# Strip pairs of the closing stage in a mixed order, and small statistics on GpSimd

### What does this kernel compute?

```python
agg = segment_sum(x[col], row, num_segments=n)          # x: nodes after the first layer
deg = segment_sum(ones, row, num_segments=n)
mean = agg / maximum(deg, 1.0)[:, None]
new = mean @ weight + x @ root_weight + bias
x = layernorm(x + new, axis=-1)                          # (v - mean) / sqrt(var + 1e-5)
```

### What was edited?

The pairs of strips go in an order QORD that spreads the heavy ones evenly among the light ones (L L H L H L L H ...), with the short last pair still last. Loads, waits, PSUM banks and stores follow this order. The inverse degrees, the shifted variance, the inverse deviation and the shifted mean of each pair are made by GpSimd, with a power of -1.0 and of -0.5 in place of VectorE's reciprocals and ScalarE's square root. GpSimd, which only loaded r here, now does both.

```diff
+QP = (C + 1) // 2
+QORD = sorted(range(QP - 1), key=lambda q: (q + 0.5) / (EARLY // 2) if q < EARLY // 2 else (q - EARLY // 2 + 1.0) / (QP - 1 - EARLY // 2)) + [QP - 1]
+ORD = [c for q in QORD for c in range(2 * q, min(2 * q + 2, C))]
...
 # sync: loads
-            for c in range(LATE_RING, C):
-                load_late(c)
-                if c == LATE_RING + 3:
+            rest = list(range(EARLY + RING, C))
+            for n in range(LATE_RING, C):
+                load_late(n)
+                while rest and ORD.index(rest[0] - RING) <= n - LATE_RING:
+                    load_last(rest.pop(0))
+                if n == LATE_RING + 3:
                     store_r(LAST[1])
-            for c in range(EARLY + RING, C):
+            for c in rest:
                 load_last(c)
...
 # gpsimd
-            for q in range(QP):
+            def invert(q):
+                n = sub(q)
+                pool.wait_ge(degs_kept, q + 1)
+                reach(pool, o_ready, 4 * (q - 1))
+                nc.gpsimd.tensor_scalar(inv[q % 2][:, 0:n], degs[:, 4 * q:4 * q + n], 1.0, SCALE, ALU.max, ALU.mult).then_inc(inv_max, 1)
+                pool.wait_ge(inv_max, q + 1)
+                nc.gpsimd.tensor_tensor(inv[q % 2][:, 0:n], inv[q % 2][:, 0:n], power[:, 4:4 + n], ALU.pow).then_inc(inv_ready, 1)
+
+            def middle(q):
+                n = sub(q)
+                pool.wait_ge(fstats, 8 * q + 2 * n)
+                reach(pool, out_ready, 4 * (q - 1))
+                nc.gpsimd.tensor_scalar(fstd[q % 2][:, 0:n], fmv[q % 2][:, 0:n, 1], EPS, None, ALU.add).then_inc(fstd_ready, 1)
+                reach(pool, fmid_ready, q)
+                nc.gpsimd.tensor_scalar(less[:, 0:n], fmv[q % 2][:, 0:n, 0], -1.0, None, ALU.mult).then_inc(fless, 1)
+                pool.wait_ge(fstd_ready, q + 1)
+                nc.gpsimd.tensor_tensor(frstd[q % 2][:, 0:n], fstd[q % 2][:, 0:n], power[:, 0:n], ALU.pow).then_inc(frstd_ready, 1)
+                pool.wait_ge(frstd_ready, q + 1)
+                pool.wait_ge(fless, q + 1)
+                nc.gpsimd.tensor_tensor(fmid[q % 2][:, 0:n], less[:, 0:n], frstd[q % 2][:, 0:n], ALU.mult).then_inc(fmid_ready, 1)
...
+            for q in range(3):
                 load_r(q)
+            pool.wait_ge(power_set, 2)
+            for q in range(QP + 1):
+                if q < QP:
+                    invert(q)
+                if q >= 1:
+                    middle(q - 1)
+                    if q + 2 < QP:
+                        load_r(q + 2)
...
 # scalar
             for q in range(QP + 1):
...
                     norm(q - 1)
-                if q < QP:
-                    deviation(q)
                 if q >= 1:
                     store_out(q - 1)
...
 # vector
             def moments(q):
...
+                reach(dve, fmid_ready, q - 1)
                 for x in range(sub(q)):
                     dve.wait_ge(fstats, 8 * q + sub(q))
                     V.bn_aggr(fmv[q % 2][:, x, :], fst[:, x, :]).then_inc(fstats, 1)
...
-            for q in range(QP + 2):
+            for q in range(QP + 1):
                 if q < QP:
                     for c in strips_in(q):
                         add_last(c)
...
-                if 1 <= q <= QP:
-                    count(q - 1)
-                if q >= 2:
-                    spread(q - 2)
-                if 1 <= q <= QP:
-                    invert(q - 1)
-                if q >= 2:
-                    middle(q - 2)
-                if 1 <= q <= QP:
+                if q >= 1:
                     output(q - 1)
                     moments(q - 1)
...
 # tensor
-            def last_unit(c):
-                bank = last_bank[c % 4]
+            def last_unit(n):
+                c, bank = ORD[n], last_bank[n % 4]
```

More of the change, by code:

```diff
@@ L695 @@
 assert STREAMED * 2 == sum(LAST_UNITS.values()) and (EARLY - STREAMED) % 4 == 0 and TWICE[-1] < OPEN - 1
+QP = (C + 1) // 2
+QORD = sorted(range(QP - 1), key=lambda q: (q + 0.5) / (EARLY // 2) if q < EARLY // 2 else (q - EARLY // 2 + 1.0) / (QP - 1 - EARLY // 2)) + [QP - 1]
+ORD = [c for q in QORD for c in range(2 * q, min(2 * q + 2, C))]
+assert EARLY % 2 == 0 and sorted(ORD) == list(range(C))
 def counted(c):
@@ L771, in stream @@
         fstd, frstd, fmid = [[m.sb(f"{x}{k}", [P, 4]) for k in range(2)] for x in ("fstd", "frstd", "fmid")]
-        tiny = m.sb("tiny", [P, 1])
+        tiny, power, less = m.sb("tiny", [P, 1]), m.sb("power", [P, 8]), m.sb("less", [P, 4])
         pse2 = m.ps("pse", 1024)
@@ L811, in stream @@
         fstats, fstd_ready, frstd_ready = m.sem("fstats"), m.sem("fstd_ready"), m.sem("frstd_ready")
-        out_ready, out_stored = m.sem("out_ready"), m.sems("out_stored", 2)
+        out_ready, out_stored, power_set, fless = m.sem("out_ready"), m.sems("out_stored", 2), m.sem("power_set"), m.sem("fless")
         block = ctx.enter_context(nc.Block())
         LAST = [Phase(0, ITER), Phase(0, ITER + 1, 3, PN)]
-        QP = (C + 1) // 2
         def late_in_of(c):
@@ L882, in body, with load_late @@
                     store_r(ph)
-            def load_late(c):
-                sp.wait_ge(strip_done, ITER * C + EARLY + c - LATE_RING + 1)
-                load_strip(sp, LAST[1], c, late[c % LATE_RING], late_in_of(c))
+            def load_late(n):
+                sp.wait_ge(strip_done, ITER * C + EARLY + n - LATE_RING + 1)
+                load_strip(sp, LAST[1], ORD[n], late[n % LATE_RING], late_in_of(n))
             sp.sem_inc(r_stored, 1)
@@ L892, in load_last @@
             def load_last(c):
-                before = c - RING + 1
-                sp.wait_ge(strip_done, ITER * C + (before if before <= EARLY else EARLY + before))
+                before = c - RING
+                sp.wait_ge(strip_done, ITER * C + (before + 1 if before < EARLY else EARLY + ORD.index(before) + 1))
                 load_strip(sp, LAST[0], c, strip[c % RING], strip_in[c % RING])
@@ L925, in load_r @@
                     pool.wait_ge(o_ready, 4 * (q - 2))
+                at = 2 * QORD[q] * LOS
                 for p in (ITER, ITER + 1):
-                    if q == p * PN // (2 * LOS):
+                    if QORD[q] == p * PN // (2 * LOS):
                         pool.wait_ge(r_stored, 16 * (p + 1) + 1)
-                pool.dma_start(rr[q % 3][:, 0:sub(q), :], h.r[2 * q * LOS:(2 * q * LOS + sub(q) * P), :].rearrange("(e p) f -> p e f", p=P)).then_inc(r_in[q % 3], 16)
+                pool.dma_start(rr[q % 3][:, 0:sub(q), :], h.r[at:at + sub(q) * P, :].rearrange("(e p) f -> p e f", p=P)).then_inc(r_in[q % 3], 16)
@@ L936, in _ @@
+            nc.gpsimd.memset(power[:, 0:4], -0.5).then_inc(power_set, 1)
+            nc.gpsimd.memset(power[:, 4:8], -1.0).then_inc(power_set, 1)
+            for q in range(3):
+                load_r(q)
+            pool.wait_ge(power_set, 2)
[6 more added lines that the diff above has]
+                        load_r(q + 2)
         @block.scalar
@@ L1033, in body @@
                     for c in range(LATE_EACH * (k - LATE_FROM), LATE_EACH * (k - LATE_FROM + 1)):
-                        load_strip(act, LAST[1], c, late[c % LATE_RING], late_in_of(c))
+                        load_strip(act, LAST[1], ORD[c], late[c % LATE_RING], late_in_of(c))
             act.sem_inc(xtb_ready, 1)
@@ L1050, in keep_degrees @@
                                made[:, 2 * (q % 2):2 * (q % 2) + n, D:2 * D + 2:D + 1]).then_inc(degs_kept, 1)
[L1052 to L1055, removed]
             def norm(q):
@@ L1067, in store_out @@
                 act.wait_ge(out_ready, 4 * q + n)
-                act.dma_start(h.out[2 * q * LOS:2 * q * LOS + n * P, :].rearrange("(e p) f -> p e f", p=P),
+                act.dma_start(h.out[2 * QORD[q] * LOS:2 * QORD[q] * LOS + n * P, :].rearrange("(e p) f -> p e f", p=P),
                               pair[q % 2][:, 0:n, :]).then_inc(out_stored[q % 2], 16)
@@ L1318, in _, with add_last @@
             add_early(STREAMED + 7, EARLY)
-            def add_last(c):
-                dve.wait_ge(strip_done, ITER * C + EARLY + c + 1)
+            def add_last(n):
+                c = ORD[n]
+                dve.wait_ge(strip_done, ITER * C + EARLY + n + 1)
                 V.tensor_tensor(sums[:, c * LOS:(c + 1) * LOS], sums[:, c * LOS:(c + 1) * LOS],
[L1323 to L1331, removed]
+                                last_bank[n % 4][:, 0:LOS], ALU.add).then_inc(strip_added, 1)
             def output(q):
@@ L1565, in _, with product @@
                 first_part(early_bank[(c - STREAMED) % 4], c, True).then_inc(strip_done, 1)
-            def last_unit(c):
-                bank = last_bank[c % 4]
-                if c == 0:
+            def last_unit(n):
+                c, bank = ORD[n], last_bank[n % 4]
+                if n == 0:
                     pe.wait_ge(z_ready, ITER + 2)
-                if c < 3:
-                    pe.wait_ge(strip_added, ITER * C + EARLY + c - 3)
-                if c == 3:
+                if n < 3:
```

(17 more changed lines are left out.)

### What did one profiled run look like?

How to read it: one execution, slowest core, us unless ns; L and a number is a source line. 1 busy time by engine, 2 the same in 40 slices (tenths; PEclk the granted TensorE clock), 3 DMA queues, 4 the chain that set the end, 5 groups by cost and what they waited for, 6 DMA issues and landing times.

```text
span 5445.9 us, 87214 instructions
## 1 busy us (share of the span) xinstructions
PE 4278.3 (79%) x30238; PEld 3646.2 (67%) x30238; DVE 2817.9 (52%) x7211; ACT 2311.8 (42%) x4231; POOL 3059.7 (56%) x3235
## 2 busy tenths in 40 slices
PE   5566878778878888878888778888788787787887
PEld 5555667666667676767676767676666666676766
DVE  4544545555545555555555555555455555455537
ACT  2344444444444444344444444444444444444424
POOL 4544555555556555565555555555555555555551
PEclk8666898989899898989897989898988898898989
DMA  7233444444445454535454545444444445454546
GB/s 212 80 88 91 125 124 127 120 129 119 130 114 144 111 144 110 142 111 142 111 140 118 133 116 133 120 130 124 124 127 121 128 119 133 115 142 115 138 119 154
DMA packets 1004902, 683.89 MB, mean 126 GB/s; under 512 B 805646, under 2 KB 844940, under 8 KB 1004081
## 3 DMA queue, kind: packets, MB, share of 16 engines
q1 hardware_dynamic: 806699, 289.30, 21.9%
q0 software_dynamic: 104896, 219.42, 14.6%
q10 hardware_dynamic: 92870, 169.50, 10.1%
HBM read 497.94 MB, written 179.87 MB: 124 GB/s over the span
## 4 chain that ended last, share of the span: by engine, by line
PE 38%; another core or an unknown queue 28%; ACT 19%; issue 8%; DVE 4%; DVEq 0%; ACTq 0%
ACT stream_a_sb L1015 14%; PE stream_psa L1410 13%; PE stream_psw L1416 7%; PE stream_pse L1401 7%; PE stream_pse L1393 6%; ACT stream_hid L946 4%; PE stream_psw L1453 1%; PE stream_psw L1454 1%; PE stream_psw L1455 1%; DVE stream_col L1128 1%; PE stream_psw L1494 1%; PE stream_pse L1416 0%; ACT L959 0%; DVE ring L1338 0%
## 5 line engine op out<-in xcount | busy, mean ns | idle before, releaser
L916 POOL DMA_INDIRECT ring<-y,ring x2495 | 2378.8, 953 | 1756.0 <-PE stream_pse L1401 872.4
L1015 ACT CAST stream_a_sb<-stream_psa 98x512 fp8e3<-98x512 f32 x3125 | 1736.5, 589 | 2522.0 <-remote 1652.9
L1410 PE MATMUL stream_psa<-stream_col,stream_row 128*98 128x256 f16 x6250 | 1274.9, 308 | 935.0 <-ACT stream_a_sb L1015 637.5
L1410 PEld LDWEIGHTS stream_psa<-stream_col,stream_row 128*98 128x98 f16 x6250 | 743.6, 139 | 1225.9 <-issue 985.6
L1106 DVE TENSOR_TENSOR ring<-stream_pse,ring 128x384 f32<-128x384 f32 x1000 | 487.0, 487 | 1782.6 <-PE stream_pse L1401 989.8
L1416 PE MATMUL stream_psw<-stream_strip,stream_z 128*128 128x256 fp8e3 x9130 | 1347.2, 280 | 25.9 <-issue 19.9
L1401 PE MATMUL stream_pse<-w1b,ring 128*128 128x128 f32 x6250 | 1132.7, 315 | 96.3 <-issue 78.1
L1401 PEld LDWEIGHTS stream_pse<-w1b,ring 128*128 128x128 f32 x6250 | 957.8, 220 | 152.7 <-issue 116.8
L1128 DVE TENSOR_TENSOR stream_col<-stream_psa,stream_twin 128x1536 f16<-128x1536 f16 x1250 | 1016.0, 815 | 0.1
L1416 PEld LDWEIGHTS stream_psw<-stream_strip,stream_z 128*128 128x128 f16 x9130 | 912.6, 100 | 143.6 <-issue 36.0
L1393 PEld LDWEIGHTS stream_pse<-stream_seg,stream_hid 128*128 128x128 f32 x6250 | 861.1, 216 | 10.5 <-issue 4.9
(11 more groups left out here) (209 smaller groups left out, 1648.8 us busy)
## 6 DMA issues: line engine op xcount, KB each, us to landing
A<-stream_a_sb ACTq DMA_DIRECT2D x625, 245.0 KB
stream_strip<-A SPq DMA_DIRECT2D x1862, 80.0 KB
ring<-in_ea_blocks_dram SPq DMA_DIRECT2D x625, 160.0 KB
ring<-y,ring POOLq DMA_INDIRECT x2500
stream_yg<-y,ring POOLq DMA_INDIRECT x625
prologue_xt<-in_xT_dram SPq DMA_DIRECT2D x14, 448.0 KB
y<-prologue_ysb SPq DMA_DIRECT2D x14, 448.0 KB
out_dram<-stream_hid ACTq DMA_DIRECT2D x24, 256.0 KB, 3.5
```

Source lines behind the costliest of these rows:

```text
L916: nc.gpsimd.indirect_dma_start(out=yg[s.c % YR][:, t, :], out_offset=None, in_=h.y, in_offset=bass.IndirectOffsetOnAxis(ap=idx[s.c // (PH ...
L1015: nc.scalar.copy(a_sb[n % AR][0:RW, j, :], psa[BANK[j]][0:RW, :], saturate=False).then_inc(a_out, 1)
L1410: last = nc.tensor.matmul(psa[BANK[j]][0:RW, e * LOS:(e + 1) * LOS], row1[s.c % 2][:, 2 * j + e, :], col1[s.c % 2][:, 2 * j + e, :], start ...
```

### What were the times without the change?

| what | value |
|---|---|
| time, median of 3 | 4218.32 us (4206.10 to 4218.94) |
| span of the profiled execution, its own time | 5445.9 us |
| TensorE matmul busy | 4278.3 us (79%) |
| VectorE busy | 2817.9 us (52%) |
| ScalarE busy | 2311.8 us (42%) |
| GpSimd busy | 3059.7 us (56%) |
| granted clock, whole span | 0.868 |
| granted clock, 5330 to 5410 us | 1.00 |

### What did the forecast say?

The prediction took a loop shared by two pairs, 3.4 us a pair, to bound the closing stage: 85 us for 25 pairs against 91, about 8 us saved with the first pairs' overlap, giving 4210 us, range 4190 to 4245.

### Did it help?

Run time went up by 1.1%.

The changed kernel takes 4252.23 us (median; 4250.67 to 4265.20) against 4207.72 us (4198.21 to 4218.94) of the kernel before beside it: a ratio of 1.0114, 95% interval [1.0101, 1.0127], or 44.5 us slower.

A forecast was written before the change was run, and what follows sets the result against it.

The forecast's parts named there:

- What bounds the stage before: Closing stage before the change: VectorE sets light pairs, 3.47 us apart; TensorE sets heavy pairs, 4.4 us each.
- the 8 us: Closing stage: saving expected from the whole change, about 8 us or 0.2%, with the overlap of the first pairs.
- What VectorE loses: Closing stage: VectorE sheds four small operations, about 0.68 us a pair, reaching about 2.8 us, below TensorE's mean of 3.0.
- the loop of waits: Closing stage: two pairs share one loop through GpSimd and ScalarE, put at 6.8 us, so 3.4 us a pair.
- small GpSimd operations: Statistics moved to GpSimd: each small operation estimated at 0.2 us, seven instructions a pair beside the load of r.
- The other side: Slow power on GpSimd: 5 us a pair, 125 us instead of 91, about 4252 us; slower by over 0.3%: chance 0.25.

### Why was the prediction wrong?

The forecast was 4210 us, in a range of 4190 to 4245; the kernel took 4252.23 us, 44.5 more than the kernel before. The main cause of the loss is this: for every pair, GpSimd's six small operations and ScalarE's normalization, store issue and copy of degrees form one ring in which no two steps overlap, and two of the steps are powers that take about 1.02 us each on GpSimd. The ring takes 5.65 us a pair, where pairs followed each other 3.47 us apart in the light part before and 4.4 us in the heavy. From the first output to the last that is 134.3 us against 90.3, and the difference of 44.0 us accounts for the measured 44.5. With the powers made multiplications of the same shape (inverses left out) the kernel took 4214.75 us and the ring 3.96 us; with the powers kept and the ring opened, by copying the degrees one pair earlier, it took 4222.27 us; with both, 4206.70 us, which the interval [0.9985, 1.0003] does not tell from the kernel before. The two terms overlap: each alone gave back 30 to 37 us, both together 45.5 and not their sum.

- What bounds the stage before. The prediction named VectorE in the light pairs and TensorE in the heavy: right. With the mixed order alone the kernel took 4198.03 us, 0.2% less (ratio 0.998 [0.9971, 0.9989]), and VectorE's 3.45 us a pair held through the stage. So the order was a gain of 8.9 us by itself; that this lies near the 8 us that the prediction gave to the whole change is chance.
- What VectorE loses. Four small operations a pair, estimated at 0.68 us (16.8 us for 25 pairs in the trace of the kernel before, so 0.67): they are gone, but VectorE got 64.0 us of waiting for GpSimd's inverse degrees in their place. Work was taken from an engine and put into the ring through which it is fed.
- The step that failed is the loop of waits: "Two pairs share the loop moments, GpSimd, normalization, degrees, GpSimd, output", put at 6.8 us for the two, so 3.4 us a pair. The data dependences do reach over two pairs, but each engine takes its work in order. GpSimd inverts the degrees of pair q before it makes the deviation of pair q - 1, and ScalarE normalizes pair q - 1 before it copies the degrees of pair q + 1. These two orders close the ring over one pair. Even with multiplications for the powers, so that every small operation took 0.20 to 0.23 us, it measured 3.96 us and not 3.4, and the kernel was slower than before by 0.2% [0.11%, 0.29%]. The Trainium skill's PSUM — Partial Sum Buffer, section Engine vs sequencer instructions, states that the queues of ScalarE, VectorE and GpSimdE are strictly first in, first out. The traces agree: GpSimd waited 1.54 us a pair for a copy that stood behind a normalization in ScalarE's program, and the wait was gone once the copy stood ahead of it.
- The second step that failed is a size: small GpSimd operations at an estimated 0.2 us each (the prediction counts seven beside the load of r, the program has six). Four of the six measured 0.20 to 0.24 us; the two powers about 1.02 us. A multiplication of the same shape took 0.20 us, so it is the power and not GpSimd's start of an instruction that costs. Taking the powers away was worth about 37 us of the time (4252.23 to 4214.75).
- The other side. The prediction named a slow power as the strongest way to a loss: GpSimd at 5 us a pair, 125 us of stage and 4252 us, with a chance of 0.25 for any loss over 0.3%. The power was slow, and the time came out at 4252.23 us, but that the numbers meet is in part luck. GpSimd itself needs 4.19 us a pair, as the run with the ring opened shows, and the rest of the 5.65 us is the taking of turns; the prediction added 34 us to a kernel before of 4218.32 us, and 44.5 us came on top of 4207.72. Since no row had a power on GpSimd, its cost was the open question of this forecast, and the range, to 4245 us, should have held the time that the text itself gave for it.

### What carries over to other kernels?

A small operation that moves to a free engine is paid twice: by its time there, and by the place it takes in that engine's order. Before it is moved, follow one unit of work through all engines in their program order and add up the ring that comes back to its start; if that is longer than the busiest engine's work on a unit, the busiest engine will wait. And an operation that no row shows on the new engine is to be timed there first: a reciprocal of 177 ns on VectorE became a power of 1.02 us on GpSimd.

### What did the runs show of the hardware?

A power of 128x4 on GpSimd took 1.04 us, and the last pair's of 128x2 took 0.71 us, while a multiplication of 128x4, in the kernel with multiplications in place of the powers, took 0.20 us. Two rows of GpSimd's last pairs in the timeline of the changed kernel:

```profile
4224.90 1.04 POOL L949 TENSOR_TENSOR stream_inv<-stream_inv,stream_power 128x4 f32<-128x4 f32 x1
...
4230.55 0.71 POOL L949 TENSOR_TENSOR stream_inv<-stream_inv,stream_power 128x2 f32<-128x2 f32 x1
```

The same maximum and multiplication of the degrees took 234 ns on GpSimd in the changed kernel and 170 ns on VectorE in the kernel before, whose row is:

```profile
L1327 DVE TENSOR_SCALAR stream_inv<-stream_degs 128x4 f32<-128x4 f32 (+1 forms) x25 | 4.2, 170 | 3.5 <-ACT stream_degs L1049 3.0
```

The Trainium skill's GPSIMD Engine Reference, section 4.1 (Engine selection), advises VectorE for elementwise additions, multiplications and maxima of a tile. These rows agree in direction.

TensorE's granted clock was lower in the slower stage: 0.85 of full speed from 4095 to 4231 us in the changed kernel, where TensorE's products waited 38.5 us for VectorE's sums, and 1.00 from 4100 to 4185 us with the mixed order alone, where they waited 6.4. In the timeline of the changed kernel TensorE waited 2.08 us before 4155.27; from 4157 to 4165 us the granted clock was 0.50, the lower of its two levels (1.2 and 2.4 GHz), and ten matmuls of a shape that had taken 1.25 us took 2.34:

```profile
4150.17 1.25 PE L1426 MATMUL stream_pse<-stream_strip,stream_z 128*128 128x256 fp8e3 x10
...
4155.27 0.71 PE L1599 MATMUL stream_psa<-wext,stream_sums 128*128 128x129 f32 x4 [2.08 <-DVE stream_sums L1357]
...
4157.22 1.49 PE L1426 MATMUL stream_pse<-stream_late,stream_z 128*128 128x256 fp8e3 x6
...
4160.92 1.23 PE L1599 MATMUL stream_psa<-wext,stream_sums 128*128 128x129 f32 x4 [2.22 <-DVE stream_sums L1357]
...
4164.08 2.34 PE L1426 MATMUL stream_psw<-stream_strip,stream_z 128*128 128x256 fp8e3 x10
...
4168.06 0.23 POOL L947 TENSOR_SCALAR stream_inv<-stream_degs 128x4 f32<-128x4 f32 x1 [1.57 <-ACT stream_degs L1090]
```

The lower clock goes with the slower stage and is not its cause: in the pair with the slowest matmuls GpSimd's first steps lie 5.68 us apart (4162.38 and 4168.06), where its neighbours have 5.65.
